# Rows stored from one buffer with their token and first expert, an earlier search in the last pair, and one block for the general path

**Profile.** The page is one execution under the profiler, slowest core; times in us unless marked ns, Lnnn a source line. Parts: engine busy times, 40 slices in busy tenths (PEclk is TensorE's granted clock), DMA queues, the critical chain, the costliest instruction groups (busy, mean ns, idle before and its releaser), DMA issues. The chain is left out here.

```text
span 1104.4 us, 17040 instructions
## 1 busy us (share of the span) xinstructions
PE 829.9 (75%) x4909; PEld 481.3 (44%) x4909; DVE 765.8 (69%) x1847; ACT 575.3 (52%) x1305; POOL 397.6 (36%) x385
## 2 busy tenths in 40 slices
PE   4888899978999839899947898735307888888452
PEld 1333344433544415345423453424307777787110
DVE  4767788968789838798864879643715666665298
ACT  5465556637558434755725445425104555565386
POOL 0000001700032833203473032774734777777200
PEclk9999999989999969999988999856557999999697
DMA  6453112411222301221310010540312333333573
GB/s 222 148 164 108 63 58 86 139 46 58 85 69 69 118 27 64 74 94 58 120 46 24 6 40 18 153 142 29 80 29 79 104 100 104 102 105 89 153 219 105
DMA packets 97126, 99.27 MB, mean 90 GB/s; under 512 B 12857, under 2 KB 71362, under 8 KB 96898
## 3 DMA queue, kind: packets, MB, share of 16 engines
q1 hardware_dynamic: 81682, 70.15, 21.3%
q0 software_dynamic: 12480, 26.57, 7.8%
q10 hardware_dynamic: 2864, 1.38, 0.6%
HBM read 70.64 MB, written 27.41 MB: 89 GB/s over the span
## 5 line engine op out<-in xcount | busy, mean ns | idle before, releaser
L1265 DVE TENSOR_TENSOR best<-unit_ps,best 128x1024 f32<-128x1024 f32 x144 | 175.8, 1221 | 134.6 <-PE unit_ps L865 131.9
L1060 ACT ACTIVATE chain_ps<-chain_ps 128x512 f32<-128x512 f32 x288 | 163.6, 582 | 135.6 <-PE chain_ps L834 134.8
L864 PE MATMUL unit_ps<-shared,parts 128*128 128x512 f16 x448 | 172.1, 384 | 8.2 <-DVE best L1265 5.2
L865 PE MATMUL unit_ps<-shared,parts 128*128 128x512 f16 x448 | 171.9, 384 | 0.0
L2134 POOL DMA_INDIRECT chosen_rows<-o_sb,target x144 | 143.7, 998 | 72.7 <-issue 40.2
L732 POOL DMA_INDIRECT rows_in<-send,slot x96 | 100.4, 1046 | 183.1 <-DVE slot L1465 115.7
L720 POOL DMA_INDIRECT heavy_got<-scaled_table,heavy_nbr x100 | 114.6, 1146 | 120.9 <-DVE heavy_nbr L1346 91.4
L823 PE MATMUL chain_ps<-shared,parts 128*128 128x512 f16 x320 | 126.4, 395 | 7.0 <-ACT chain_ps L1060 6.7
L824 PE MATMUL chain_ps<-shared,parts 128*128 128x512 f16 x320 | 125.9, 393 | 0.0
L1245 DVE TENSOR_SCALAR shared<-shared 128x4096 f16<-128x4096 f16 x96 | 116.9, 1229 | 0.6 <-ACT shared L1009 0.6
L2199 ACT ACTIVATE hT<-h_ps,params_at 128x128 f32<-128x128 f32 x288 | 82.3, 368 | 63.6 <-PE h_ps L2160 63.6
(11 more groups left out here) (185 smaller groups left out, 1379.5 us busy)
## 6 DMA issues: line engine op xcount, KB each, us to landing
adj_sb<-in_adj_t SPq DMA_DIRECT2D x31, 1024.0 KB, 5.2
x_in<-rows_in SPq DMA_DIRECT2D x144, 64.5 KB
got<-chosen_rows SPq DMA_DIRECT2D x31, 256.0 KB, 3.3
scaled_table<-n_next SPq DMA_DIRECT2D x8, 512.0 KB, 3.4
out<-y SPq DMA_DIRECT2D x16, 256.0 KB, 2.2
chosen_rows<-o_sb,target POOLq DMA_INDIRECT x144
shared<-in_L_ffn_w SPq DMA_DIRECT2D x1, 2048.0 KB, 9.2
heavy_got<-scaled_table,heavy_nbr POOLq DMA_INDIRECT x100
```

The lines of the kernel that those rows point to most:

```text
L864: t_.matmul(dst, parts[:, h, HI, run, :], m, start=(run == runs[0]), stop=False)
L865: ins = t_.matmul(dst, parts[:, h, LO, run, :], m, start=False, stop=(run == runs[-1]))
L1060: s_.activation(chain_ps[:, bank, :], chain_ps[:, bank, :], ACT.Relu).then_inc(relued, 1)
L1265: v.tensor_tensor(mine, unit_ps[n % 2][:], mine, ALU.max).then_inc(unit_used, 1)
```

**Old kernel.**

| what | value |
|---|---|
| median of 3 runs (range) | 1106.6 us (1104.08 to 1113.04) |
| profiled execution, its span | 1106.19 us, 1104.4 us |
| busy share of the span | TensorE 75%, VectorE 69%, ScalarE 52%, GpSimd 36% |
| 0 to 712 us (main loop), busy | TensorE 593.38, VectorE 537.07, ScalarE 389.44, GpSimd 187.76 us |
| 712 to 744 us (heavy rows of the last pair), busy | TensorE 13.29, VectorE 15.52, ScalarE 7.33, GpSimd 24.51 us |
| 744 to 800 us (last token groups), busy | TensorE 25.11, VectorE 32.25, ScalarE 21.04, GpSimd 32.09 us |
| 800 to 832 us (list, passage to the experts), busy | TensorE 0.00, VectorE 6.04, ScalarE 0.00, GpSimd 9.59 us |
| 832 to 1046 us (experts), busy | TensorE 172.37, VectorE 120.25, ScalarE 113.91, GpSimd 143.66 us |
| 1046 to 1104.4 us (results), busy | TensorE 25.72, VectorE 54.72, ScalarE 43.62, GpSimd 0.00 us |

**Computes.**

```python
# layer 1: for each node the maximum over its first S = 25 neighbours
scores = where(adj != 0, -arange(N), -inf)
vals, idx = top_k(scores, 25)
agg = max over valid idx of layernorm(x)[idx]      # and 0 where degree <= 25
x = x + relu(concat([layernorm(x), agg], -1) @ W + b)
# layer 2
m = layernorm(x)
topk_vals, topk_idx = top_k(m @ gate_w + gate_b, 2)
topk_w = softmax(topk_vals)
h = relu(m @ w1[e] + b1[e]);  expert_out = h @ w2[e] + b2[e]
moe = sum over the two chosen experts of topk_w * expert_out
x = x + layernorm(m + moe) * gamma + beta
```

**Modification.**

- m lies in rows of 130 words: 128 channels, the token, the first expert. The indirect transfers read these rows; the send buffers, their copies and their semaphore are gone. The list of slots has a ring of 4.
- The expert step works out where a row goes: if the first expert that came with it is not the tile's expert, 8192 is added to the token. The expert's number lies as a 643rd word in its parameter row.
- In the last pair the search steps stand in earlier slots, and so do reduction, mending and the token groups after it.
- The two blocks of the general path (not run with these inputs) are one, whose token part is a loop.

```diff
-CW = C + 1
+CW = C + 2
+TOKEN_AT, FIRST_AT = C, C + 1
-W1_AT, W2_AT, B2_AT, B1_AT, PARAMS = 0, F, F + FC * C, F + FC * C + C, F + FC * C + C + FC
+W1_AT, W2_AT, B2_AT, B1_AT = 0, F, F + FC * C, F + FC * C + C
+EXPERT_AT, PARAMS = B1_AT + FC, B1_AT + FC + 1
-SEND_RING = 3
+SLOT_RING = 4
...
-        agg_T = sb("agg_T", [P, TILES * P])
-        m_all = agg_T[:].rearrange("p (t c) -> p t c", c=C)
+        token_rows = sb("token_rows", [P, GROUPS, GT * CW])
+        m_all = token_rows[:].rearrange("p g (a k) -> p (g a) k", k=CW)
...
-        general_maxima(nc, x, adj, priority, const, x_sb, mean_sb, rstd, agg_T, flag, past_semaphores)
-        general_tokens(nc, W, b, gate_w, gate_b, gate_consts, x_sb, mean_sb, rstd, agg_T, m_all, flag, gap, run, grid,
-                       nobody, weight_all, tile_row, tile_expert, rows_in, const, eps)
+        general_path(nc, x, adj, W, b, gate_w, gate_b, gate_consts, priority, const, x_sb, mean_sb, rstd, m_all, flag,
+                     past_semaphores, gap, run, grid, nobody, weight_all, tile_row, tile_expert, rows_in, eps)
...
         def flags_slot(p):
-            return heavy_slot(p, 1, 9) if p == LAST else heavy_slot(p, 2, 1)
+            return heavy_slot(p, 1, 7) if p == LAST else heavy_slot(p, 2, 1)
...
         def choose_slot(p, a):
             if p == LAST:
-                return heavy_slot(p, 2, 1 + 2 * (a // 8))
+                return heavy_slot(p, 2, -2 if a < 4 else 0 if a < 8 else 1)
...
         def number_slot(p):
-            return heavy_slot(p, 2, 5) if p == LAST else heavy_slot(p, 2, 8)
+            return heavy_slot(p, 2, 3 if p == LAST else 8)
...
         def next_slot(p, r):
             if p == LAST:
-                return (heavy_slot(p, 2, 9), heavy_slot(p, 3, 1), heavy_slot(p, 3, 3), heavy_slot(p, 3, 4))[r]
+                return heavy_slot(p, 2, (6, 7, 9, 11)[r])
...
         def reduce_slot(p, part):
             if p == LAST:
-                return END + 7
+                return END + 4
...
         def mend_slot(p, half):
-            return END + 8 + half if p == LAST else heavy_slot(p, 5, 4 + 2 * half)
+            return END + 5 + half if p == LAST else heavy_slot(p, 5, 4 + 2 * half)
...
-            first = END + 3 if q == TOKEN_SETTLED + 1 else END + 9 + LATE_PERIOD * (q - TOKEN_SETTLED - 2)
+            first = END + 3 if q == TOKEN_SETTLED + 1 else END + 6 + LATE_PERIOD * (q - TOKEN_SETTLED - 2)
...
             def scatter(q):
-                pool.wait_ge(sent, q + 1)
+                pool.wait_ge(m_made, q + 1)
+                pool.wait_ge(first_set, q + 1)
                 pool.wait_ge(slot_ready, q + 1)
...
-                            out=rows_in, in_=sends[send_of(q)][:, c, a, :], in_offset=None,
-                            out_offset=bass.IndirectOffsetOnAxis(ap=slot[:, send_of(q), col], axis=0),
-                        ).then_inc(scattered[send_of(q)], 16)
+                            out=rows_in, in_=m_all[:, q * GT + a, :], in_offset=None,
+                            out_offset=bass.IndirectOffsetOnAxis(ap=slot[:, q % SLOT_RING, col], axis=0),
+                        ).then_inc(scattered[q % SLOT_RING], 16)
...
             def make_m(q):
                 act.wait_ge(norm_ready, q + 1)
                 act.wait_ge(lin_done, q + 1)
+                if q == 0:
+                    act.wait_ge(token_consts_in, 16 * 5)
+                s_.copy(m_all[:, q * GT:(q + 1) * GT, TOKEN_AT], token_numbers[:, q, 0, :])
...
-            def fill_send(q):
...
-                for c in range(2):
-                    s_.copy(send[:, c, :, 0:C], m_all[:, q * GT:(q + 1) * GT, :])
-                s_.copy(send[:, :, :, C],
-                        row_numbers[:, q * 2 * GT:(q + 1) * 2 * GT].rearrange("p (c a) -> p c a", c=2)).then_inc(sent, 1)
...
             def choose_experts(q):
                 dve.wait_ge(pick_steps, 3 * q + 3)
+                dve.wait_ge(lin_done, q + 1)
+                v.tensor_copy(m_all[:, q * GT:(q + 1) * GT, FIRST_AT], pickf[:, 0, :]).then_inc(first_set, 1)
...
             def targets(k):
                 dve.wait_ge(xT_ready, k + 1)
+                dve.wait_ge(at_ready, k + 1)
                 if k >= SLOTS:
                     dve.wait_ge(stored[k % SLOTS], LOADED * (k // SLOTS))
-                v.tensor_tensor(target[:, k % SLOTS, :], x_in[:, k % SLOTS, :, C],
+                v.tensor_tensor(differs[:], x_in[:, k % SLOTS, :, FIRST_AT], at[:, k % AT_RING, :, EXPERT_AT],
+                                ALU.not_equal).then_inc(differs_made, 1)
+                dve.wait_ge(differs_made, k + 1)
+                v.scalar_tensor_tensor(wanted_row[:], differs[:], float(B * N), x_in[:, k % SLOTS, :, TOKEN_AT],
+                                       ALU.mult, ALU.add).then_inc(row_wanted, 1)
+                dve.wait_ge(row_wanted, k + 1)
+                v.tensor_tensor(target[:, k % SLOTS, :], wanted_row[:],
                                 nowhere[:, k * HALVES:(k + 1) * HALVES], ALU.min).then_inc(target_ready, 1)
...
+            v.tensor_copy(params[:, :, EXPERT_AT], const[:, P:P + E]).then_inc(id_set, 1)
+            dve.wait_ge(id_set, 1)
```

More of the change, by code:

```diff
@@ L271, in maxima_and_tokens @@
 def maxima_and_tokens(nc, x, adj, adj_t, W, b, gate_w, gate_b, small, priority, counting, marks, moe_small,
-                      nowhere_rows, const, eps, x_sb, mean_sb, rstd, agg_T, m_all, flag, shared, gap, in_front, grid,
+                      nowhere_rows, const, eps, x_sb, mean_sb, rstd, token_rows, m_all, flag, shared, gap, in_front, grid,
                       nowhere, nobody, weight_all, tile_row, tile_expert, rows_in, expert_loads):
@@ L369, in maxima_and_tokens @@
         spotf = sb("spotf", [P, 2 * GT])
[L370 to L383, removed]
+        slot = sb("slot", [P, SLOT_RING, 2 * GT], I32)
         lists = Lists(sb, "all", parts[0:1, :, :, :, :].rearrange("p h k t c -> p (h k t c)").bitcast(F32)[:, 0:MOE_TILES * E],
@@ L394, in maxima_and_tokens @@
         adj_rows = adj.rearrange("b i j -> (b i) j")
-        scattered = [sem(f"scattered{k}") for k in range(SEND_RING)]
+        scattered = [sem(f"scattered{k}") for k in range(SLOT_RING)]
         small_in = sem("small_in")
@@ L745, in _ @@
                         scatter(q)
-            for k in range(SEND_RING):
-                pool.wait_ge(scattered[k], 16 * 2 * GT * len([q for q in range(GROUPS) if send_of(q) == k]))
+            for k in range(SLOT_RING):
+                pool.wait_ge(scattered[k], 16 * 2 * GT * (GROUPS // SLOT_RING))
         @block.tensor
@@ L927, in lin @@
                     t_.matmul(dst, nT[:, a, :], W_sb[:, 0, :], start=False, stop=False)
-                    ins = t_.matmul(dst, agg_T[:, q * GN + a * P:q * GN + (a + 1) * P], W_sb[:, 1, :], start=False,
+                    ins = t_.matmul(dst, token_rows[:, q, a * P:(a + 1) * P], W_sb[:, 1, :], start=False,
                                     stop=(a == GT - 1))
@@ L1178, in _ @@
                 for step, run_step in (("turn_n", keep_nT), ("turn_m", keep_mT), ("n", take_n),
-                                       ("std", token_deviation), ("m", make_m), ("send", fill_send)):
+                                       ("std", token_deviation), ("m", make_m)):
                     for tq in range(GROUPS):
@@ L1462, in make_slots @@
                 dve.wait_ge(spot_steps, 2 * q + 2)
-                if sent_earlier(q) > 0:
-                    dve.wait_ge(scattered[send_of(q)], 16 * 2 * GT * sent_earlier(q))
-                v.tensor_copy(slot[:, send_of(q), :], spotf[:]).then_inc(slot_ready, 1)
+                if q >= SLOT_RING:
+                    dve.wait_ge(scattered[q % SLOT_RING], 16 * 2 * GT * (q // SLOT_RING))
+                v.tensor_copy(slot[:, q % SLOT_RING, :], spotf[:]).then_inc(slot_ready, 1)
             v.memset(in_front[:, 0, :], 0.0).then_inc(run_ready, 1)
@@ L1559, in maxima_and_tokens, with general_path @@
     return semaphores
-def general_maxima(nc, x, adj, priority, const, x_sb, mean_sb, rstd, agg_T, flag, past_semaphores):
+def general_path(nc, x, adj, W, b, gate_w, gate_b, gate_consts, priority, const, x_sb, mean_sb, rstd, m_all, flag,
+                 past_semaphores, gap, in_front, grid, nobody, weight_all, tile_row, tile_expert, rows_in, eps):
     with ExitStack() as ctx:
@@ L1588, in general_maxima @@
         tile_agg = sb("tile_agg", [P, C])
+        agg_T = sb("gen_agg_T", [P, TILES * P])
+        expert_ids = const[:, P:P + E]
+        queue_start = grid[:, 0:GT * E].rearrange("p (a e) -> p a e", a=GT)
+        token_numbers = grid[:, GT * E:GT * E + 2 * TILES]
+        W_sb = sb("gen_W", [P, 2, C])
+        bias_rows = sb("gen_bias_rows", [P, C])
+        gate_rows = sb("gen_gate_rows", [P, E])
+        gw_sb = sb("gen_gate_w", [P, E])
+        earlier = sb("gen_earlier", [P, 2, P], F16)
+        EARLIER, ALL = earlier[:, 0, :], earlier[:, 1, :]
+        n_grp = sb("gen_n_grp", [P, GT, C])
+        nT = sb("gen_nT", [P, GT, P])
```

(180 more changed lines are left out.)

408 lines of the change are left out of this document (27 added, 381 removed).

**After the run.** Change in run time: -3.4%.

The kernel after the change takes 1071.16 us (median of 4 runs, 1066.64 to 1074.33) against 1107.73 us before (median of 4, 1104.08 to 1113.04): ratio 0.9663, 95% interval 0.9609 to 0.9717. It is faster, and by more than twice what was forecast.

A forecast was written before the change was run, and what follows sets the result against it. GpSimd's queue of row scatters was taken to set the end after the main loop, its scatters coming nearly back to back in the expert stage. Terms -13 -1 -5 +5 = -14 took 1106.6 to about 1092 us, 8 in 10 between 1080 and 1107.

The forecast's parts named there:

- the removal of the send copies: ScalarE no longer makes the send copies; it does not set the end behind the main loop: -1 us.
- The earlier search: Last pair's gathers move four slots of 4.0 us forward, removing VectorE's 12.52 us wait: about -13 us at the last scatter.
- the search's price in the loop: Main loop: the search, pressed into fewer slots, costs 0 to 2 us, charged at 0.
- the gathers pass group 8's scatter in the queue: GpSimd's queue: the gathers, moved four slots forward, also pass group 8's eight scatters; no separate size given.
- One block of the general path fewer: Between 812 and 829 us one block fewer is passed, taken as a third of those 17 us: -5 us.
- The expert stage: Two dependent VectorE operations add 30 us over 72 steps, mostly hidden in 29.8 us of idle time: +5 us charged.
- the 203 us of the forecast: Expert stage: GpSimd's 144 scatters of 998 ns and 40.2 us of issue fill about 184 of 203 us of scattering.
- The way to a slower kernel: Expert stage: odd 643-word parameter row copied half again as slowly, VectorE the limit: +32 us there, about 1120 us in all.

**Why the prediction was wrong, though it named the right direction.**

**The main cause.** Of the 36.6 us by which the kernel became faster, some 30 come from one thing: ScalarE no longer waits for a send buffer in the main loop. Before, groups 0 to 9 shared one buffer, and ScalarE could fill it only when the scatter before had landed. That scatter twice stood in GpSimd's queue behind 25 neighbour gathers of 1.25 us and more each. ScalarE waited 24.66 us and 24.04 us; TensorE, which needed ScalarE's copies out of PSUM, waited 21.84 and 21.21 us behind it. With the buffer gone and the search left in its old slots the loop ended 29.8 us sooner (677.2 against 707.0 us); the two steps of the loop that held the waits became 29.9 us shorter. With the wait alone put back into the new kernel it took 1121.46 instead of 1071.16 us; with the copies alone put back, 1071.22 us; with nothing but the copies placed four slots later in the old kernel, 1088.97 instead of 1107.57 us.

**The step that failed.** The forecast looked for the gain behind the main loop and charged the removal of the send copies at -1 us, since ScalarE does not set the end there. It never asked what the removed code waited for. ScalarE's list of waits had the row, 48.7 us in two waits for the send buffer's scatter, in the very loop that was charged at zero; this missing term of about 30 us is why the measured time lies below the range of 1080 to 1107 us. The measured terms, about -30 us for the wait, -1 for the search, -5.2 up to the first scatter of the experts and +0.5 behind it, add up to about -36 us; two other misses, some 12 us too much hoped of the search and 4.5 us too much charged to the expert stage, worked against each other.

**The earlier search: -13 us forecast, about -1 measured.** The forecast let the last pair's search move four slots of 4.0 us and VectorE's wait for neighbour rows vanish, and with it nearly all of the idle queue before the first group that needs them, for 13 us at the last scatter. That much came about: the wait went from 12.52 us to none, the idle queue before that group from 11.90 to 2.17 us. With the search in its old slots both were back (11.54 and 11.97 us). Two other things took the gain away. First, the forecast charged the search's price in the loop at 0, and it was 6.6 us: from group 12's maxima to the last ones the loop took 130.8 us with the earlier search and 124.2 without. It arises in one step of the loop, which took 46.4 against 39.1 us. There the adjacency rows' gather was issued behind group 7's scatter, and VectorE waited 5.42 us for it; the rest of that step's 7.3 us is not explained. Second, behind the loop the earlier search won 7.5 us and not 13. Group 11's scatter, which needs none of the last pair's neighbour rows, started 40.5 us after the loop's last maxima (38.8 us before the change), now after 8.60 us of idle queue, so ahead of it nothing was won. With the old slots the kernel took 1074.46 us, 3.3 us more; the intervals of the two ratios overlap (0.9641 to 0.9747, 0.9609 to 0.9717), so whether the earlier search gains anything stays open.

That the gathers pass group 8's scatter in the queue, which the forecast counted as a gain, can be one only without the shared buffer: with the wait back, it made a third wait of 25.1 us.

**One block of the general path fewer: -5 us forecast, about right, but by luck.** From the last scatter to the first copy of parameters the stretch went from 17.9 to 13.7 us, and to the first scatter of the experts from 30.1 to 24.9 us. The reason was not the one assumed, a third of the passage for each block: a nearly empty block put in again cost 1.25 us up to the first copy and 2.2 us up to the first scatter, in one execution.

**The expert stage: +5 us forecast, +0.5 us measured in the two profiles.** The two operations that work out where a row goes came at 159 and 162 ns, as forecast, and VectorE's wait for stores fell from 29.8 to 8.0 us. From the first scatter to the end are 262.9 us before and 263.4 after. The other kernels with the two operations have 263.6 to 265.9 us and the old kernel with later copies 262.4, so the price lies between 0.5 and 3.5 us. The scatters of the old kernel took 187 us from the first to the end of the last (841.48 to 1028.73), and not the 203 us of the forecast; so they stand even closer together than it said.

**The way to a slower kernel did not come about.** The forecast feared that the parameter row, now an odd 643 words, would be copied half again as slowly. It is copied in 516 ns against 514 for 642 words. The Trainium skill, "VectorE: DVE Perf Modes", section "Mode 2×_2P — use both read ports for one tensor", says that a copy with one source within SBUF may handle two elements at a time where the outermost dimension is even, or odd and of equal size at both ends. The trace agrees: the odd row, of equal size at both ends, lost no speed.

The Trainium skill, "DMA: Bandwidth & Descriptors", section "SWDGE vs HWDGE vs iDMA", states that only one queue is allocated for the transfers that GpSimd issues. The trace does not contradict this, but shows an order of issue and not a number of queues: group 1's scatter starts at 389.36 us, right after the last gather at 388.11 us, though ScalarE had been waiting for it since 376.6 us (401.24 less 24.66).

**What to carry to other kernels.**

Before pricing the removal of a buffer by the time of its copies, look up in the list of waits what its writer waits for, in every stage: here ScalarE, waiting 24.66 us for a free buffer, did none of its other work, and TensorE, which needed that work, stood still for 21.84 us. A scatter that frees a buffer should not be queued behind a long burst of gathers on the same engine, or the buffer has to go; a second buffer, the other way out, was not tried here. Moving a step to an earlier slot brings it forward only as far as its inputs and the queues it passes through allow.

**What the runs showed of the hardware that was not expected.**

Some 21 us of extra copies by ScalarE in the main loop and behind it cost nothing that can be measured (1071.22 against 1071.16 us), while 48.7 us of its waits cost about 30 us. A nearly empty block that five engines pass over cost 1.25 us in one execution, while 4.2 us went from the same stretch with the old second block.

The waits also showed in TensorE's clock. In the kernel before, TensorE did nothing from 385 to 400 us, and its granted clock fell to 0.50 (390 to 405 us), the lower of its two levels (1.2 GHz). Its first matrix products after the wait took 0.59 to 0.63 us against 0.38 us ahead of it, and from 405 to 410 us the granted clock was 0.90 again. From 380 to 410 us it was 0.66 in the mean, and 0.89 in the kernel after the change. What this alone cost was not separated from the wait.
